# Two cross attentions: the output bias as a one-row matrix product, and the key masks loaded and converted later

**Trace summary.** How to read it: one execution, slowest core, us unless ns; L and a number is a source line. 1 busy time by engine, 2 the same in 40 slices (tenths; PEclk the granted TensorE clock), 3 DMA queues, 4 the chain that set the end, 5 groups by cost and what they waited for, 6 DMA issues and landing times. The chain is left out here.

```text
span 1779.3 us, 21192 instructions
## 1 busy us (share of the span) xinstructions
PE 1456.7 (82%) x6565; PEld 874.7 (49%) x6565; DVE 923.0 (52%) x1756; ACT 543.3 (31%) x1011; POOL 678.2 (38%) x955
## 2 busy tenths in 40 slices
PE   7999999999999776999699876668679983199950
PEld 4565555555555663445466532224434543077740
DVE  4665665566554557454440379983765534011125
ACT  3444544444454321434322230004313331022100
POOL 4778777878778324000100114552510002500024
PEclk9999999999999888999899888779889985599985
DMA  3321212121213235520000000000423102334313
GB/s 94 83 78 39 64 42 49 42 60 48 47 44 101 83 76 70 134 38 2 1 0 0 1 1 0 0 0 1 111 36 56 20 1 66 113 108 131 97 62 109
DMA packets 73604, 93.81 MB, mean 53 GB/s; under 512 B 15025, under 2 KB 50882, under 8 KB 73154
## 3 DMA queue, kind: packets, MB, share of 16 engines
q1 hardware_dynamic: 70034, 84.30, 19.1%
q0 software_dynamic: 3072, 8.39, 1.5%
q10 hardware_dynamic: 432, 0.26, 0.0%
HBM read 46.00 MB, written 16.91 MB: 35 GB/s over the span
## 5 line engine op out<-in xcount | busy, mean ns | idle before, releaser
L710 ACT ACTIVATE x_tok<-mla_banks 128x512 f32<-128x512 f32 (+3 forms) x384 | 168.4, 489 | 297.3 <-PE mla_banks L603 290.7
L485 POOL TENSOR_TENSOR mla_sums_by_key<-mla_sums_by_key,x_tok 128x512 f32<-128x512 f32 (+3 forms) x256 | 225.2, 901 | 25.2 <-POOL x_tok L462 11.7
L183 POOL TENSOR_TENSOR ln_rstd<-ln_var_eps,minus_half 128x16 f32<-128x16 f32 x6 | 17.5, 2920 | 523.9 <-DVE ln_var_eps L174 523.9
L619 PE MATMUL mla_banks<-x_tok,mla_v_tok 128*64 128x512 f32 (+3 forms) x768 | 145.7, 500 | 23.9 <-POOL x_tok L462 22.7
L783 DVE TENSOR_REDUCE mla_part_max<-mla_banks 128x1 f32<-128x512 f32 (+3 forms) x256 | 132.5, 578 | 59.9 <-PE mla_banks L545 33.9
L602 PE MATMUL mla_banks<-mla_q_split,mla_k_high 128*128 128x512 f32 (+3 forms) x384 | 147.0, 391 | 0.9 <-DMA mla_q_and_shift<-mla_shift_rows 0.7
L1296 ACT ACTIVATE x_scratch<-x_banks 128x512 f32<-128x512 f32 x160 | 90.7, 600 | 136.0 <-PE x_banks L1222 101.6
L603 PE MATMUL mla_banks<-mla_q_and_shift,mla_k_low_and_one 128*128 128x512 f32 (+3 forms) x384 | 130.0, 347 | 0.0
L1357 DVE TENSOR_REDUCE x_neg_max<-x_banks 128x2 f32<-128x308 f32 x256 | 107.3, 471 | 39.4 <-PE x_banks L1189 38.7
L1691 PE MATMUL gla_acc<-gla_q_state,gla_collect 128*128 128x512 f32 x128 | 83.7, 788 | 48.4 <-POOL gla_q_state L1767 48.2
L1767 POOL TENSOR_TENSOR gla_q_state<-gla_state,gla_q_chan 128x1024 f32<-128x1024 f32 x32 | 77.1, 2410 | 112.3 <-DVE gla_state L1888 112.3
(11 more groups left out here) (264 smaller groups left out, 2979.6 us busy)
## 6 DMA issues: line engine op xcount, KB each, us to landing
mla_k_high<-mla_k_high SPq DMA_DIRECT2D x64, 128.0 KB, 2.3
mla_q_and_shift<-mla_q_split SPq DMA_DIRECT2D x64, 128.0 KB, 2.3
mla_inv_sum<-mla_inverse_sums SPq DMA_DIRECT2D x32, 256.0 KB, 3.9
x_q_stack<-x_chan_high SPq DMA_DIRECT2D x64, 128.0 KB
moe_w<-in_moe_w SPq DMA_DIRECT2D x16, 512.0 KB, 6.1
rows_by_expert<-zeros SPq DMA_DIRECT2D x10, 512.0 KB, 4.1
moe_x_expert<-rows_by_expert SPq DMA_DIRECT2D x8, 640.0 KB, 5.0
results_by_expert<-moe_y_expert SPq DMA_DIRECT2D x8, 640.0 KB, 4.0
```

Of the source, the lines that this page charges most:

```text
L485: nc.gpsimd.tensor_tensor(so_far, before, pT[:, slot + h, 0:n], ALU.add).then_inc(add_done, 1)
L619: done = nc.tensor.matmul(outp[HEAD[h], BANK - n:], v[:, half * SEQ_TILES + j, h, :], pT[:, slot + h, 0:n], start=(j == 0), stop=(j == QT ...
L710: nc.scalar.activation(pT[:, c % PR, 0:n], ring_t[:, c % TR, 0:n], ACT.Exp).then_inc(exp_done, 1)
```

**Starting point.**

- median of 3 runs: 1781.27 us (1777.69 to 1782.13)
- the profiled execution: its time, its span: 1781.06 us, 1779.3 us
- TensorE (PE) busy: 1456.7 us, 82%
- VectorE (DVE) busy: 923.0 us, 52%
- GpSimd (POOL) busy: 678.2 us, 38%
- ScalarE (ACT) busy: 543.3 us, 31%
- bias addition on GpSimd (L1145), twice: 8.81 and 8.84 us, from 677.78 and from 1286.04 us
- key mask conversion (L1401), first piece, of the two attentions: 9.02 us (from uint8) and 6.02 us (from int32)
- key mask conversion (L1401), second piece, of the two attentions: 1.21 and 1.21 us

**Reference program.**

```python
x = layernorm(x + latent_attention(x))
x = layernorm(x + xattn_0(x, ctx, mask0))        # q, k, v with biases
x = layernorm(x + lora_ffn(x))
x = layernorm(x + gated_linear_attention(x))
x = layernorm(x + xattn_1(x, ctx, mask1))        # block-diagonal q, k, v
x = layernorm(x + expert_ffn(x))

def xattn(x, ctx, mask):
    q, k, v = heads(x @ Wq + bq), heads(ctx @ Wk + bk), heads(ctx @ Wv + bv)
    scores = where(mask hides, -1e18, q @ k.T) / 4
    return (softmax(scores) @ v) @ Wo + bo
```

**Change tried.** The output bias is no longer added to the residual by GpSimd. Instead each "out" use ends its accumulation with a third product, of a row of ones (1x128) with the bias row (1x256). The semaphore that VectorE waited on goes with the addition. The two key-major masks are loaded after the first group's queries have been stacked, and VectorE converts them after the first group's 32 maxima and the "rows" copy that follows them, instead of after 16 maxima.

```diff
         @block.sync
         def _(sp):
             sp.dma_start(raw_tok, ...).then_inc(mask_tok_loaded, 16)
-            sp.dma_start(raw_key, d[name + "_mask_key"][0:P, :]).then_inc(mask_loaded, 16)
-            sp.dma_start(raw_rest, d[name + "_mask_key"][P:2 * P, :]).then_inc(mask_loaded, 16)
...
             for m in range(KT):
                 stack_queries(0, m)
+            sp.dma_start(raw_key, d[name + "_mask_key"][0:P, :]).then_inc(mask_loaded, 16)
+            sp.dma_start(raw_rest, d[name + "_mask_key"][P:2 * P, :]).then_inc(mask_loaded, 16)
             sp.wait_ge(setup, 1)
...
             core.start_zeroing(pool)
-
-            pool.wait_ge(w_loaded, LOADS)
-            nc.gpsimd.tensor_tensor(core.x[:, :, :], core.x[:, :, :],
-                                    bias_out[:, :].rearrange("p (o c) -> p o c", o=1).to_broadcast([P, TILES, D]),
-                                    ALU.add).then_inc(bias_added, 1)
...
                     for k in range(KT):
-                        done = nc.tensor.matmul(bank[:, 0:D], yT[:, a % 2, k, :], w["o"][:, k, :], start=(k == 0), stop=(k == KT - 1))
+                        nc.tensor.matmul(bank[:, 0:D], yT[:, a % 2, k, :], w["o"][:, k, :], start=(k == 0), stop=False)
+                    done = nc.tensor.matmul(bank[:, 0:D], core.ones_row[0:1, :], bias_out[0:1, :], start=False, stop=True)
                 done.then_inc(n_done, 1)
...
                 side_use(use)
-                if use == ("maxima", 0, (0, HALF // 2)):
+                if use[0] == "rows":
                     dve.wait_ge(mask_loaded, 32)
                     for dst, src in ((mask_key[:, :], raw_key), (mask_rest[:, :], raw_rest)):
                         nc.vector.tensor_scalar(dst, src, 0.0, mask_value[1], op, ALU.mult).then_inc(mask_ready, 1)
-            dve.wait_ge(bias_added, 1)
             for g in range(GROUPS + 1):
```

More of the change, by code:

```diff
@@ L1051, in cross_attention @@
         t_done, exp_done, pv_done, yq_done = sem("scores_done"), sem("exp_done"), sem("pv_done"), sem("yq_done")
-        s_dve, bias_added = sem("dve_steps"), sem("bias_added")
+        s_dve = sem("dve_steps")
         block = st.enter_context(nc.Block())
```

**After the run.** New time over old: 1.005, so close to no change.

| | before | changed |
|---|---|---|
| median | 1779.25 us (1777.69 to 1782.13, 7 runs) | 1788.53 us (1785.66 to 1791.45, 7 runs) |
| span of the profiled execution | 1779.3 us | 1786.2 us |
| PE busy | 1456.7 us | 1480.4 us |
| DVE busy | 923.0 us | 911.4 us |

The ratio is 1.005, with a 95% interval of 1.0038 to 1.0062: slower by 9.3 us, half a percent, and clear of the noise.

A forecast was written before the change was run, and what follows sets the result against it. VectorE was taken to set the pace in the prologues, TensorE in the main stretch (117 of 123 us busy). A gain of about 20 us against a cost of about 23 made it about 3 us slower: 1784 us, range 1774 to 1792.

The forecast's parts named there:

- Both stalls go: First score products: TensorE's waits of 10.13 and 7.12 us at the mask conversions vanish without GpSimd's addition, giving 17.2 us.
- Gain of about 20 us: Both attentions: 17.2 us from the stalls plus about 3 us from products after them no longer at reduced clock.
- Each product costs up to 0.83 us: Value products on TensorE: one begins 1.69 us after the last with a bias product, 0.86 us without.
- strongest counter-case of the forecast: One-row products cost only streaming time, about 0.43 us each (14 us), both stalls go: near 1775 us; faster had 0.27.
- Total cost of about 23 us: 32 one-row products on TensorE: 24 us, plus 1 to 2 us in the second tail, a little hidden in gaps.
- that surcharge: Second attention's tail: 1 to 2 us extra at the lower clock, where each output waits for its product.

**Why the prediction was right in its direction, and where its sizes were off.**

The main cause of the measured 9.3 us: TensorE, the engine that limits both attentions, got 32 one-row products, and these cost 25.5 us. With them left out, and nothing else undone, the kernel took 1763.67 us, 16.2 below the kernel before. The stalls that went gave back less than the products took. Moving the masks was enough for the stalls to go: with the masks later and GpSimd still adding the bias the kernel took 1763.54 us, 16.3 below the kernel before. On top of that the other half of the change, the bias on TensorE, only cost. The forecast was 1784 us, a little slower, and the measured 1788.53 us lies in its range of 1774 to 1792. Its two misses, a gain too large by 2 to 4 us and a cost too small by about 3, went the same way; they did not cancel by luck.

**Both stalls go, about 17 us, as GpSimd's addition is what slows the mask conversion: right as a mechanism.** With the addition removed and the masks left in place the conversion fell from 9.02 to 1.23 us and TensorE's stall from 10.13 to 2.34 us. The kernel before shows how the two meet. The addition started at 677.78 and ran 8.81 us, to 686.59; the conversion started at 678.65 and ended at 687.67, 1.08 us after it. In the second attention the addition ended at 1294.88 and the conversion at 1295.96, again 1.08 us later:

```profile
1286.04 8.84 POOL L1145 TENSOR_TENSOR x_tok<-x_tok,x_bias_out 128x4096 f32<-128x4096 f32 x1
...
1289.94 6.02 DVE L1401 TENSOR_SCALAR x_mask_key<-x_scratch 128x2048 bf16<-128x2048 int32 x1
```

Alone the conversion takes 1.20 us. So it did not run slowly; it did nearly all its work after the addition. The Trainium skill's page "SBUF — State Buffer", section "Who interferes with whom", says that VectorE in its faster modes and GpSimd share a pair of ports and that the one that starts second blocks until the first is done; this case agrees, with the 1.08 us twice. It also says that on trn2 tensor_reduce is not held up by this, and the trace of the kernel with the masks later and the addition kept agrees: 16 row maxima beside the addition took 6.26 us, and 6.26 us without one in the changed kernel.

**Gain of about 20 us: a little too much; measured 17.9 us in the two prologues, 16.2 and 16.3 of the whole time in the two kernels without bias products.** A prologue runs from an attention's first query product to its first score product; what follows is the main stretch, up to ScalarE's last copy of a product sum, and the tail, up to the layer norm. The first prologue gave 12.1 us, its stall of 10.13 and about 2 more, as forecast. The second gave 5.9 us where the 7.12 us of its stall and some of the clock were counted on. A longer wait earlier in it took 3.6 us back, of which a shorter wait behind it (for the stacked queries, 1.98 us before) made up a part. With the key masks loaded later, the token mask came to VectorE later (its conversion started 8.5 us after the first query product, against 7.1), now behind the start of a clearing of GpSimd that runs from 1274.68 to 1278.20 us. In the kernel before the conversion started under the clearing ahead of that one, ended 1.30 us after it, and came before the next:

```profile
1270.49 4.36 POOL L1118 MEMSET x_k_stack<- 64x2464 f32 x2
1273.92 2.23 DVE L1386 TENSOR_SCALAR x_mask_tok<-x_scratch 128x2464 bf16<-128x2464 int32 x1 [3.81 <-DMA x_scratch<-in_x_mask]
1274.91 4.69 POOL L1121 MEMSET x_q_stack<- 128x4096 f32 x1
```

The changed kernel's timeline, second attention:

```profile
1274.68 3.52 POOL L1121 MEMSET x_q_stack<- 128x4096 f32 x1
1275.08 4.42 DVE L1382 TENSOR_SCALAR x_mask_tok<-x_scratch 128x2464 bf16<-128x2464 int32 x1 [5.19 <-DMA x_scratch<-in_x_mask]
...
1280.68 4.46 PE L1154 MATMUL x_banks<-ctx_chan,x_wk_stack 128*128 128x308 f32 x8 [9.95 <-DVE x_k_stack L1331]
```

The conversion took 4.42 us in place of 2.23, and the key products behind it waited 9.95 us where the kernel before has 6.38. The three other kernels with the masks moved (no bias products, products over 128 rows, the addition kept) were alike, 3.97 to 4.35 us; the one with one-row products and the masks left in place took 2.44 us. Why the mask landed later was not tried.

**Each product costs up to 0.83 us, probably 0.7 to 0.8 in the main stretch: right.** It was read from value products with and without such a product, and the main stretches grew by 0.70 us for each. Most of this, 0.43 us, are the columns; the rest is that neither the weight load of the one-row product nor the next load is hidden. With the same bias through 128 rows (identity times the bias tile, as many columns) the load starts ahead of its product, the step from the bias product to the next one is 0.43 us in place of 0.63, and the kernel took 1774.18 us: 5.1 us less in the main stretches and 10.3 less in the tails. So the strongest counter-case of the forecast, products at streaming cost and about 1775 us, is what 128 rows give, not one.

**Total cost of about 23 us, 1 to 2 us of it for the low clock in one tail: the term that was mis-sized.** The main stretches cost 16.7 us; the tails 9.8, where 8 products at 0.75 us and that surcharge had been about 7.5. In a tail each output waits for its products, the addition and the copy for the next in turn. The last two additions of the second tail, before (3.44 us apart) and in the changed kernel (4.59):

```profile
1464.99 0.42 DVE L1376 TENSOR_TENSOR x_tok<-x_banks,x_tok 128x256 f32<-128x256 f32 x1 [2.23 <-PE x_banks L1207]
1468.43 0.42 DVE L1376 TENSOR_TENSOR x_tok<-x_banks,x_tok 128x256 f32<-128x256 f32 x1 [2.23 <-PE x_banks L1207]
...
1470.62 0.42 DVE L1372 TENSOR_TENSOR x_tok<-x_banks,x_tok 128x256 f32<-128x256 f32 x1 [3.38 <-PE x_banks L1203]
1475.21 0.42 DVE L1372 TENSOR_TENSOR x_tok<-x_banks,x_tok 128x256 f32<-128x256 f32 x1 [3.38 <-PE x_banks L1203]
```

TensorE's granted clock is 0.50 in both stretches (1.2 GHz; 1.00 is 2.4 GHz), so a product costs 1.15 us there, and not the 0.83 at most that was read at 1.00. The first attention's tail, which had run at a granted clock of 0.79, ran at 0.63, so the work beside its products stretched as well: without any bias product that tail took 14.68 us at 0.79 and, in another kernel, 16.32 at 0.62. Next to nothing was hidden in TensorE's gaps: its idle time in the main stretches went from 5.7 to 5.5 us and stayed at 4.8.

**What stays open:** the clock. The four tails measured with one-row products had 0.58 to 0.63; of the six without any bias product on TensorE four had 0.77 to 0.79 and two 0.58 and 0.62; those with 128 rows had 0.89 and 1.00. That the one-row products keep the clock low there is likely from this, and not shown, since a tail without them also had 0.58. Why the weight load of a one-row product is not started early stays open too.

**What to carry to other kernels.**

Work moved to the limiting engine is priced on that engine, with its neighbours, before it is called small: one row of weights cost 0.70 us where 128 rows cost 0.49. A short VectorE operation that lasts many times its due, and ends just after a GpSimd operation, is likely waiting for it. Moving it in time can be enough: here that alone (masks later, addition kept) made the kernel 16.3 us faster. Taking the addition away alone still left TensorE standing 2.34 us for the two conversions, in each attention. A transfer moved in the queue also moves what its data starts, and that can meet the next GpSimd operation.

**What the runs showed of the hardware.**

A one-row fp32 weight load takes as long as one of 128 rows (184 and 190 ns, medians), and only the 128-row one started under the product before it: the engine for the loads stood idle ahead of each of the 32 one-row products, 0.40 us on average, and ahead of none of the 128-row ones. The Trainium skill's page "TensorE: Matmul & The Clock Gate", section "LDWEIGHTS (loading the stationary operand)", says that the load's time follows the columns and not the rows; the two durations agree. The same page, section "The mechanism", says that a load is pulled ahead of running products where it goes to other rows of the array or to a background buffer of weights. The 128-row load at 765.09 us, 0.22 us ahead of its product, fits this; that the one-row load at 766.35 us was not pulled ahead is not told there.

A GpSimd clearing, which reads nothing from SBUF, held up VectorE's conversion just as the addition did. In the second attention of all six kernels the conversion of the token mask ended 1.28 to 1.30 us after the clearing that ran when it started. It also works the other way: in the kernel before the next clearing started at 1274.91 us, while that conversion ran to 1276.15, and took 4.69 us where it took 3.52 in the changed kernel.
